# A 3-tap convolution by four products for two outputs, a regrouped beginning, ones by DMA, and values projected last

### What is the reference?

```python
h = tok(x)                                   # embedding, 4-tap causal convolution, rotation, RMS norm
# state-space block, on n = layernorm(h)
xc = conv1d(n, conv_w, pad=1) + conv_b       # 3 taps, 256 -> 512 channels
u  = silu(xc @ in_w.T + in_b)                # 512 channels; in_w is folded into conv_w by the kernel
delta = softplus(u @ dt_w.T + dt_b)
Bt, Ct = u @ Bp_w.T + Bp_b, u @ Cp_w.T + Cp_b        # 16 states each
y  = scan(exp(delta * A), delta * u * Bt, Ct)        # over the tokens
h  = h + (y + u * Dskip) @ out_w.T + out_b
h  = h + experts(layernorm(h))               # 4 experts, the best 2 of them for each token
q, k, v = split(layernorm(h) @ W_qkv)        # 16 heads of 16, q and k rotated, causal
h  = h + (softmax(q k / 4) @ v) @ W_o
h  = h + tile_ffn(layernorm(h))              # one of 8 matrices for each token, chosen by its position
```

### What was edited?

Two neighbouring outputs of the 3-tap convolution, which took six products, are made from four. With x0 to x3 the four inputs and w0, w1, w2 the taps, m0 = (x0 - x2) w0, m1 = (x1 + x2)(w0 + w1 + w2)/2, m2 = (x2 - x1)(w0 - w1 + w2)/2, m3 = (x1 - x3) w2; even = m0 + m1 + m2, odd = m1 - m2 - m3. The weights are made once. In each element DVE and POOL make four 128x1024 sums and differences, PE makes 16 products of 2 matmuls with 512 columns, ACT copies the first product of each block out of PSUM, DVE adds the others, and ACT applies the silu to 1,024 columns at once. All four pairs of the layer norm are transposed ahead of the first product; before, the first group came after three.

B and C of the two token halves are put into two column groups of one PSUM bank. The constant rows of ones in attention come by DMA, not by POOL memsets. The values are projected after all of q and k and copied out after nine units of scores. The loads are in four groups with a semaphore each, the routing is worked out first, its rank takes 2 matmuls instead of 44, the token ids are cleared and loaded early, and the gathered matrices are held in other buffers until they are saved.

```diff
@@ ahead of the loop: SP
-            for dst, src in loads:
-                sp.dma_start(dst ..., src).then_inc(weights_in.sem, 16)
-            sp.wait_ge(prep_mm.sem, PREP_MM)
-            sp.wait_ge(prep_dve.sem, PREP_DVE)
...
+            load(route_loads, route_in)
+            load(table_loads, table_in)
+            load(conv_loads, conv_in_sem)
             sp.wait_ge(ids_clear.sem, 1)
             load_ids(0)
+            load(rest_loads, rest_in)
+            sp.wait_ge(prep_mm.sem, TABLE_MM)
+            sp.dma_start(trig, a["c_trig"]).then_inc(trig_in.sem, 16)
@@ ahead of the loop: PE (ranks)
-            for i in range(NT):
-                rank_of = ps[:, 7, (NT + i) * TILES:(NT + i + 1) * TILES]
-                mm(rank_of, earlier, route[:, i, :], start=True, stop=(i == 0))
-                for r in range(i):
-                    mm(rank_of, all_ones, route[:, r, :], start=False, stop=(r == i - 1))
...
+            mm(ps[:, 7, NT * TILES:2 * NT * TILES], earlier, route_bf, start=True, stop=True)
+            mm(ps[:, 7, 2 * NT * TILES:3 * NT * TILES], all_ones, route_bf, start=True, stop=True)\
+                .then_inc(prep_mm.sem, 1)
@@ ahead of the loop: ACT
             act.wait_ge(prep_dve.sem, PREP_DVE)
+            act.wait_ge(w_saved.sem, 16 * 4)
@@ PE, the convolution
+MINIMAL = (1, 2, 0, 3)
+ROUTE_STEPS = {5: 2, 6: 2, 7: 2, 8: 2, 9: 2, 10: 2, 11: 1, 12: 1, 13: 1, 14: 1}
-ROUTE_STEPS = {1: 3, 2: 3, 3: 3, 4: 3, 5: 3, 6: 1}
-                turn(b, 0, 0, pairs=range(3))
+                turn(b, 0, 0, pairs=range(4))
...
-                    for m in range(K3 * DC):
-                        k, c = m // DC, m % DC
-                        last = mm(ps[:, n % 4, :], conv_in[:, k, c, f * P:(f + 1) * P],
-                                  xT[:, c, half * HALF + k:half * HALF + k + HALF],
-                                  start=(m == 0), stop=(m == K3 * DC - 1))
+                for n in range(PRODUCTS):
+                    f, m = n // len(MINIMAL), n % len(MINIMAL)
+                    j = MINIMAL[m]
+                    if f == 0:
+                        if m < 2:
+                            pe.wait_ge(taps_dve.sem, taps_dve.at(b, m + 1))
+                        else:
+                            pe.wait_ge(taps_pool.sem, taps_pool.at(b, m - 1))
+                    elif m == 0:
+                        pe.wait_ge(first_copied.sem, first_copied.at(b, f))
+                    else:
+                        pe.wait_ge(u_sum.sem, u_sum.at(b, n - 3))
+                    for c in range(DC):
+                        last = mm(ps[:, m, :], conv_in[:, j, c, f * P:(f + 1) * P], differences[:, j, c, :],
+                                  start=(c == 0), stop=(c == DC - 1))
                     last.then_inc(u_mm.sem, 1)
@@ PE, B and C
-                for half in range(NH):
-                    pe.wait_ge(u_ready.sem, u_ready.at(b, EC * NH - 1 + half))
-                    for e in range(EC):
-                        last = mm(ps[0:2 * NS, 4 + half, :], bc_w[:, e, :],
+                pe.wait_ge(u_ready.sem, u_ready.at(b, EC))
+                alone(pe)
+                for e in range(EC):
+                    for half in range(NH):
+                        last = mm(ps[2 * NS * half:2 * NS * (half + 1), 4, :], bc_w[:, e, :],
                                   u[:, e, half * HALF:(half + 1) * HALF], start=(e == 0), stop=(e == EC - 1))
@@ DVE and POOL, the four inputs of the products
+                tt(differences[:, 1, :, :], tap(1), tap(2), ALU.add).then_inc(taps_dve.sem, 1)
+                tt(differences[:, 2, :, :], tap(2), tap(1), ALU.subtract).then_inc(taps_dve.sem, 1)
+                sorted_statistics(b)
...
+                for j in (0, 3):
+                    nc.gpsimd.tensor_tensor(differences[:, j, :, :], tap(1 if j else 0), tap(3 if j else 2),
+                                            ALU.subtract).then_inc(taps_pool.sem, 1)
@@ DVE, the sums (m == 0 is ACT's copy)
+                if m == 1:
+                    tt(partial_odd, partial[:, f % 2, :], ps[:, m, :], ALU.subtract).then_inc(u_sum.sem, 1)
+                    tt(partial[:, f % 2, :], partial[:, f % 2, :], ps[:, m, :], ALU.add).then_inc(u_sum.sem, 1)
+                elif m == 2:
+                    tt(even, partial[:, f % 2, :], ps[:, m, :], ALU.add).then_inc(u_sum.sem, 1)
+                else:
+                    tt(odd, partial_odd, ps[:, m, :], ALU.subtract).then_inc(u_sum.sem, 1)
@@ PE, the projections of attention
                 project(0, 0, 0)
                 project(1, 4, 0)
-                pe.wait_ge(qk_turned.sem, qk_turned.at(b, 2))
+                project(2, 0, 2)
+                project(3, 4, 4)
+                pe.wait_ge(qk_turned.sem, qk_turned.at(b, 6))
                 for i in range(NT):
                     for c in range(DC):
                         last = mm(tile_bank(i), xT[:, c, span(i)], w_v[:, c, :], start=(c == 0),
                                   stop=(c == DC - 1))
                 last.then_inc(v_mm.sem, 1)
-                project(2, 4, 4)
-                pe.wait_ge(v_ready.sem, v_ready.at(b, 1))
-                project(3, 0, 6)
@@ POOL, the rows of ones
-                for r in range(2):
-                    pool.memset(stack[r][1][STACK:STACK + SHIFT, :, :], 1.0).then_inc(att_set.sem, 1)
@@ SP
+                    sp.dma_start(stack[r][1][STACK:STACK + SHIFT, :, :], a["c_ones"].bitcast(BF16))\
+                      .then_inc(att_in.sem, 16)
```

More of the change, by code:

```diff
@@ L272, in build @@
         pe_T = buf_u[0:PDIM, 3328:3328 + 512].bitcast(F32)
[L273 to L279, removed]
+        token_rows = xn[:, :, :].rearrange("p i n -> p (i n)")
+        table_f = token_rows[:, 0:1024]
+        table_r = token_rows[:, 1024:2048]
+        sigs_T = buf_y[0:PDIM, 3200:3200 + TILES]
+        sign_T = buf_y[0:PDIM, 3216:3216 + TILES]
+        a_log = buf_y[:, 3232:3232 + NS * EC].rearrange("p (n c) -> p n c", c=EC)
+        route_bf = buf_y[:, 3296:3296 + NT * TILES // 2].bitcast(BF16)
+        so_far = buf_y[:, 3328:3328 + NT * TILES].rearrange("p (i t) -> p i t", t=TILES)
+        earlier = buf_y[:, 2176:2176 + P // 2].bitcast(BF16)
+        all_ones = buf_y[:, 2304:2304 + P // 2].bitcast(BF16)
+        route = buf_y[:, 3392:3392 + NT * TILES].rearrange("p (i t) -> p i t", t=TILES)
         place = buf_y[:, 2432:2432 + NT * TILES].rearrange("p (i t) -> p i t", t=TILES)
@@ L299, in build @@
         trig = buf_delta[:, :].rearrange("p (i n) -> p i n", i=NT)
+        taps_sum = token_rows[:, 0:DC * E].rearrange("p (c n) -> p c n", c=DC)
+        differences = buf_du[:, :].rearrange("p (j c s) -> p j c s", j=K3 + 1, c=DC)
+        partial = buf_y[:, 2 * S + 2 * D:2 * S + 2 * D + 2 * HALF].rearrange("p (r s) -> p r s", r=2)
+        partial_odd = buf_y[:, 2 * S + 2 * D + 2 * HALF:4 * S]
         rotated = buf_du[:, 0:1024].rearrange("p (r n) -> p r n", r=2)
@@ L493, in build @@
         stored = signal("stored", 16)
[L495 to L506, removed]
-        ]
@@ L527, in _, with load @@
         def _(sp):
-            for dst, src in loads:
-                sp.dma_start(dst if isinstance(dst, bass.AP) else dst.ap(), src).then_inc(weights_in.sem, 16)
-            sp.wait_ge(prep_mm.sem, PREP_MM)
-            sp.wait_ge(prep_dve.sem, PREP_DVE)
+            def load(group, done):
+                for dst, src in group:
+                    sp.dma_start(dst if isinstance(dst, bass.AP) else dst.ap(), src).then_inc(done.sem, 16)
             def place_quad(b, g):
@@ L615, in _ @@
                 sp.dma_start(head_rot, a["c_head_rot"]).then_inc(att_in.sem, 16)
+                for r in range(2):
+                    sp.dma_start(stack[r][1][STACK:STACK + SHIFT, :, :], a["c_ones"].bitcast(BF16))\
+                      .then_inc(att_in.sem, 16)
                 sp.wait_ge(out_mm.sem, out_mm.at(b, STEPS))
@@ L853, in _ @@
                 norm_and_turn(b, 0, 0)
-                sorted_deviation(b)
                 turned = 0
[L857 to L860, removed]
+                for n in range(PRODUCTS):
+                    f, m = n // len(MINIMAL), n % len(MINIMAL)
+                    if m == 0:
+                        act.wait_ge(u_mm.sem, u_mm.at(b, n + 1))
+                        if f >= 2:
+                            act.wait_ge(u_sum.sem, u_sum.at(b, n - 5))
+                        nc.scalar.activation(partial[:, f % 2, :], ps[:, 0, :], ACT.Copy).then_inc(first_copied.sem, 1)
+                    if n == 0:
+                        sorted_deviation(b)
                     for j in range(turned, min(turned + ROUTE_STEPS.get(n, 0), SORTED)):
@@ L863, in _ @@
                     turned += ROUTE_STEPS.get(n, 0)
+                    if m == len(MINIMAL) - 1:
+                        act.wait_ge(u_sum.sem, u_sum.at(b, n + 1))
+                        nc.scalar.activation(u[:, f, :], u[:, f, :], ACT.Silu,
+                                             bias=u_bias[:, f:f + 1]).then_inc(u_ready.sem, 1)
```

(118 more changed lines are left out.)

215 lines of the change are left out of this document (128 added, 87 removed).

### Where does the old version spend its time?

The page is one execution under the profiler, slowest core; times in us unless marked ns, Lnnn a source line. Parts: engine busy times, 40 slices in busy tenths (PEclk is TensorE's granted clock), DMA queues, the critical chain, the costliest instruction groups (busy, mean ns, idle before and its releaser), DMA issues.

```text
span 5633.6 us, 70424 instructions
## 1 busy us (share of the span) xinstructions
PE 4594.5 (82%) x21145; PEld 2069.0 (37%) x21145; DVE 3869.5 (69%) x6490; ACT 2136.8 (38%) x2850; POOL 2362.7 (42%) x1541
## 2 busy tenths in 40 slices
PE   3878888788887888878887888878888787887886
PEld 2315333163332634226341353415433163331633
DVE  2597655976569774786739875497755976559763
ACT  0253253523444234442435325253253522435233
POOL 2195213941158311773118631195212942149311
PEclk7878899788987889878897789978798788987888
DMA  4242322513134041441224332242322414235042
GB/s 142 105 169 77 72 70 80 174 53 78 61 118 164 32 69 68 140 151 43 41 80 158 122 64 43 80 165 91 72 55 86 172 59 80 62 108 176 32 68 87
DMA packets 187460, 530.56 MB, mean 94 GB/s; under 512 B 22566, under 2 KB 66954, under 8 KB 179658
## 3 DMA queue, kind: packets, MB, share of 16 engines
q1 hardware_dynamic: 178650, 501.57, 29.3%
q0 software_dynamic: 8368, 23.73, 1.3%
HBM read 457.32 MB, written 67.11 MB: 93 GB/s over the span
## 4 chain that ended last, share of the span: by engine, by line
PE 41%; issue 17%; POOL 17%; DVE 15%; DVEq 4%; ACT 3%; DMA 2%; SPq 1%; POOLq 0%; ACTq 0%
POOL buf_scan L725 11%; PE ps L1135 6%; DVE part_max L1810 5%; PE ps L1328 5%; PE ps L1414 4%; PE ps L1361 3%; PE ps L1396 2%; POOL xT L706 2%; PE ps L1089 2%; PE ps L1264 2%; PE ps L1286 2%; DVE buf_du L1699 2%; PE ps L1203 2%; DVE exp_bn L1690 2%; DVEq L1692 1%
## 5 line engine op out<-in xcount | busy, mean ns | idle before, releaser
L725 POOL TENSOR_TENSOR buf_scan<-buf_scan,buf_decay 128x1024 f32<-128x1024 f32 x512 | 1196.1, 2360 | 220.2 <-DVE buf_scan L1675 220.2
L1810 DVE TENSOR_REDUCE part_max<-ps 128x1 f32<-128x512 f32 (+3 forms) x1216 | 729.3, 654 | 194.0 <-PE ps L1364 121.2
L913 ACT ACTIVATE ps<-buf_delta,neg_a 128x1024 f32<-128x1024 f32 x512 | 572.5, 1118 | 680.6 <-DVE buf_scan L1675 676.5
L997 ACT ACTIVATE buf_decay<-ps 128x1024 f32<-128x1024 f32 (+2 forms) x640 | 590.3, 939 | 565.2 <-PE ps L1396 562.6
L1178 PE MATMUL ps<-buf_scan,ident 64*64 64x512 f32 x4096 | 749.0, 814 | 37.1 <-POOL buf_scan L725 36.1
L1168 PE MATMUL ps<-w_v,pick_state 96*128 96x512 bf16 x1024 | 416.0, 498 | 332.9 <-DVE xT L1656 175.1
L782 POOL TENSOR_SCALAR_AFFINE_SELECT buf_decay<-buf_decay 128x256 f32<-128x256 f32 (+1 forms) x384 | 183.7, 483 | 1003.2 <-ACT buf_decay L997 1001.9
L1675 DVE TENSOR_TENSOR_SCAN buf_scan<-ps,xT 128x1024 f32<-128x1024 f32 x256 | 580.2, 2276 | 24.6 <-ACT ps L913 23.1
L1675 DVE TENSOR_TENSOR_SCAN buf_scan<-ps,xn 128x1024 f32<-128x1024 f32 x256 | 580.5, 2275 | 19.1 <-ACT ps L913 15.0
L1168 PEld LDWEIGHTS ps<-w_v,pick_state 96*128 96x128 bf16 x1024 | 68.8, 105 | 923.7 <-DVE xn L1656 372.0
L693 POOL DMA_INDIRECT w_stream<-sorted_out_dram,slot x72 | 68.6, 953 | 739.2 <-DMA sorted_out_dram<-buf_scan 718.1
(11 more groups left out here) (237 smaller groups left out, 7604.1 us busy)
## 6 DMA issues: line engine op xcount, KB each, us to landing
buf_decay<-c_rows_dram SPq DMA_DIRECT2D x512, 512.0 KB, 4.1
qk_parts<-buf_delta SPq DMA_DIRECT2D x32, 768.0 KB, 3.5
buf_u<-qk_parts SPq DMA_DIRECT2D x192, 128.0 KB, 5.6
buf_delta<-in_c_trig SPq DMA_DIRECT2D x9, 2048.0 KB, 9.0
buf_decay<-sorted_h_dram SPq DMA_DIRECT2D x9, 1920.0 KB, 8.0
sorted_out_dram<-buf_scan SPq DMA_DIRECT2D x27, 640.0 KB, 3.3
w_stream<-in_w_moe SPq DMA_DIRECT2D x8, 2048.0 KB, 9.9
w_stream<-w_sorted SPq DMA_DIRECT2D x8, 2048.0 KB, 7.7
```

The costliest lines, as they stand in the source:

```text
L725: nc.gpsimd.tensor_tensor(scan[:, k % RING, :], scan[:, k % RING, :], c_rows[:, k % RING, :], ALU.mult).then_inc(read_out.sem, 1)
L913: nc.scalar.activation(decay[decay_slot(k)], delta[:, c, :], ACT.Exp, scale=neg_a[:, n, c:c + 1]).then_inc(decay_ready.sem, 1)
L997: nc.scalar.activation(probs_view(n % PROBS, cols, heads), heads_view(2 + 2 * (n % SLOTS), cols, heads), ACT.Exp, scale=float(DH) ** -0.5) ...
L1810: nc.vector.tensor_reduce(part_max[:, i, s0 // HALF, heads[0]:heads[-1] + 1], raw_view(bank, cols, heads), AX_X, ALU.max)\
```

### How fast was the old version?

| what | value |
|---|---|
| median of 3 runs | 5641.01 us (5640.51 to 5645.55) |
| the profiled execution's own time, its span | 5635.32 us, 5633.6 us |
| granted TensorE clock, mean | 0.846 of full |
| PE busy | 4594.5 us, 82% |
| DVE busy | 3869.5 us, 69% |
| POOL busy | 2362.7 us, 42% |
| ACT busy | 2136.8 us, 38% |
| chain that ended last | PE 41%, issue 17%, POOL 17%, DVE 15% |

### What was predicted before the run?

TensorE was taken to bound the u stage; 12 us there and 4.5 in attention, cut from 16.5 to 15 an element for bubbles, give 120 for eight, plus 38 at the beginning: 158 us less, 5483 us, range 5430 to 5550.

### Faster or slower?

Change in run time: -4.3%.

The changed kernel takes 5403.11 us (median of 4, 5396.98 to 5405.14) where the kernel before takes 5642.24 us (5640.51 to 5645.55): ratio 0.9574, 95% interval 0.9557 to 0.9590, 239 us less. The profiled execution took 5402.32 us, its span is 5400.6 us. The prediction was 5483 us, with a range of 5430 to 5550.

A forecast was written before the change was run, and what follows sets the result against it.

The forecast's parts named there:

- the term for the ones by DMA: Rows of ones in attention, by DMA in place of POOL memsets: the prediction has no term and no time for them.
- the beginning: Start of the kernel: routing first and rank in two matmuls start the gathers some 50 us earlier; 38 us counted once.
- u stage: Convolution with routed steps, bound by TensorE: 16 products at 28.3 us replace eight groups at 42.5; net 12 us with B and C.
- B and C: End of the u stage: 16 records in 7.05 us run two at a time in two column groups, 3.5 us less.
- the values: Attention, values projected after q and k: first scores 7 us earlier, copy costs about 2 us, 4.5 us net an element.
- the last addition and silu: End of the u stage: B and C wait for an addition and a 1,024-column silu, some 2 us added.
- the later start: Start of the u stage: first product waits for the fourth transpose, its copy and a DVE operation, about 3 us added.
- The way to the other side that was named: Products wait for ACT's copy and DVE's additions; PE idles about 25 us an element, clock falls, 5660 us; slower outcome 0.03.
- ScalarE's wait for the saved matrices: Beginning: ACT now waits for the save of the matrices, eating part of the some 50 us; 38 us counted.
- bubbles: Between products and additions in each element: the 16.5 us gain is taken as 15, so 120 us for eight elements.

### Why was the prediction wrong?

The direction was right and the gain too small: 158 us were forecast, 239 us came, and 5403 us lies below the range of 5430 to 5550. The step that failed is the term for the ones by DMA, which the prediction puts at nothing and gives no reason for; it measured 45 us. The second is the beginning, 38 us forecast and 65 measured in the trace. The measured outcome is made of the shorter u stage, that is the convolution with the routed steps between its products (with six products put back the kernel took 5483.9 us in place of 5403.1, so about 80 us; B and C another 24 us in the trace, which no run put back alone), of a beginning that is 65 us shorter, and of 45 us from a stall of VectorE behind GpSimd's memsets that the DMA of the ones removed. With the two memsets put back alone the kernel takes 5437.1 us, inside the range. That the miss is not larger is in part luck: the values, counted for 36 us, brought 13 to 28 by the runs.

- **The u stage.** The prediction took 14 us out of each element for the products, 2 us back for the last addition and silu, and 3 us back for the later start. The traces have 12.3 us for the stage and 2.3 us for the start. B and C were to give 3.5 us and gave 3.0. This sum was right: PE limits the stage (busy for 48.2 of 50.4 us), and DVE's additions stay behind it. The way to the other side that was named, PE idle for 25 us an element while it waits for these additions, did not come.
- **The ones by DMA: left out.** The prediction has no term for the memsets that go away. In the kernel before, two memsets of 3.51 us (three partitions, 4,096 columns) ran beside the layer norm ahead of the experts, and VectorE's two tensor_scalar operations, 0.73 us of work, lasted 6.40 us, until 0.15 us after the end of the second memset. The transposes and the experts wait for them. That is 5.7 us an element, 45 us in eight. With the memsets put back alone the stall is there again (6.39 us; 33.0 us from the output projection to the experts for 27.4) and the kernel takes 5437.1 us; with the ones by DMA as the only change to the kernel before, that stretch is 27.4 us and the kernel takes 5582.1 us against 5651.4.
- **The beginning: right mechanism, wrong size.** The gathers of the routed matrices were to start some 50 us earlier, with part of it eaten by ScalarE's wait for the saved matrices, 38 us in all. They start 70.5 us earlier (31.5 us, not 102.0), and that wait costs at most about 1 us: the first element goes from token product to convolution in 29.5 us, the later ones in 28.4. The end of the stretch is set by the last load at 56.5 us and the work on the convolution's weights behind it. What was mis-sized is how much ran in series before: with three points of the old order put back (all loads awaited, the product of weights first, the token ids behind the gathers) the first token product is 50.0 us later. Of the 15 us left, 13 stand ahead of the first gather (issued at 89.0 us with the old order and the 2 matmuls for the rank, at 102.0 in the kernel before, which runs 44 of them). At the end of the kernel 34 of the 50 us are seen (5436.8 us); the other 16 are mostly in attention, which was longer in the changed kernel's trace than in any other run with the same code for it, so that they may be a matter of that group of runs. Waiting for all loads alone costs 18.6 us at the first token product and 3 to 17 us at the end, by the run that it is compared with.
- **The values last: counted for 4.5 us an element, worth some 1.6 to 3.5.** The prediction read the last wait before the first scores, VectorE's turn at 644.54, and took it for the only one. In the kernel before, the DMAs that place q and k landed 43.7 to 45.8 us after the start of the projections, and the first scores began at 44.9 to 46.5: the second limit stood 0.3 to 2 us behind the first. When the turn came earlier, PE waited 6.19 us for the DMA. With the values back in between the kernel took 5414.1 us, 11 us more; its trace has 12.6 us more than the changed kernel's from the projections to W_o, and 21 to 28 more than those of four other runs with the values last.
- **The experts' stage** is 21 us shorter in the trace, which nobody forecast. Some 17 us follow the granted clock: in the kernel before, two elements take 103.3 us and six take 105.4 to 106.5. The windows of one of each kind read as follows (window; length, PE busy, granted clock, DMA share, GB/s),

```profile
1171.00:1274.00 103.00, 90.81 (x433) 0.90 0.06 21
1844.00:1951.00 107.00, 94.24 (x435) 0.87 0.05 20
```

and in the kernel after every element has the short form, 102.8 us, at 0.90. The other 4 us are 0.5 us in each element: in the kernel before, GpSimd's memset of the buffer for the values (2.02 us) ran beside the layer norm at the end of this stage, and two tensor_scalar operations took 1.23 us in place of 0.73; in the changed kernel the memset waits for that layer norm. The first two memsets do not settle the clock: taken out of the kernel before, alone, they left seven of eight elements in the short form (103.3 us), but put back into the changed kernel they left seven of eight at 102.8 us as well. What sets the clock there stays open.

The sum, in us: forecast 96 for the u stage with B and C, 36 for the values, 12 deducted for bubbles, 38 for the beginning. In the traces of the two kernels: 104, 7, none, and 65; and, unforecast, 45 for the stall and 21 in the experts' stage, with some 9 lost in other stretches. The 7 for the values is low for the reason given: attention is long in this trace of the changed kernel.

### What carries over to other kernels?

An engine with little to do can still hold up a busy one. Look in the trace for instructions that take far longer than others of their form (here 6.40 us for 0.73), and see what another engine ran until the moment they ended; a share of busy time hides it, because the stalled engine counts as busy. The changed kernel still has one such place in each element: one tensor_scalar of the layer norm ahead of attention takes 1.35 us in place of 0.41 and ends 0.15 us after a GpSimd addition of 1.3 us; what its removal would bring was not tried. And where one wait is taken away, read the landing time of the next thing that the same instruction needs: what comes off that wait is the distance between the two, here about 1 us and not 7.

### What did the runs show of the hardware?

VectorE's tensor_scalar from SBUF to SBUF (128x256 of 32 bits) does not get through beside a GpSimd memset: two operations that take 0.73 us took 6.40, and each of them ended 0.15 us after one of the two memsets. Beside a GpSimd addition of two SBUF inputs one of them took 1.35 us in place of 0.41, in every kernel here. bn_stats beside the first of the memsets took its usual 0.75 us for two, and the maxima that VectorE takes out of PSUM kept their 0.67 us beside the memset of the third stack's rows of ones, which has the same size. This agrees with the Trainium skill, "SBUF — State Buffer", section "Who interferes with whom": VectorE and GpSimd share one pair of ports, tensor_scalar can use both of VectorE's pairs, and whoever comes second is blocked for the whole instruction, while tensor_reduce never contends. Who came second is seen for the first pair (the memset starts at 1156.66, the operation at 1157.58); the second operation's record starts 0.09 us before its memset's, and it was blocked all the same. A memset's time goes by the elements of a partition and not by the partitions: 3 partitions of 4,096 elements of 16 bits take 3.51 us, 128 partitions of 2,304 elements of 32 bits take 2.02 us, and of 2,048 elements 1.80 us, in both kernels.

The same page says that a VectorE operation with two SBUF inputs contends with a GpSimd instruction that reads SBUF. The changed kernel shows it: VectorE's second difference of the taps takes 2.92 us beside GpSimd's two, where the first takes 1.23 us, and GpSimd's pair takes 5.69 us. PE shows no gap behind it: it is busy with the products that need the inputs made first.
